# A two-layer graph network on one core: node transfers of 128 rows, LayerNorm statistics and row constants in PSUM

**Profiler page.** The page is one execution under the profiler, slowest core; times in us unless marked ns, Lnnn a source line. Parts: engine busy times, 40 slices in busy tenths (PEclk is TensorE's granted clock), DMA queues, the critical chain, the costliest instruction groups (busy, mean ns, idle before and its releaser), DMA issues.

```text
span 8587.5 us, 80134 instructions
## 1 busy us (share of the span) xinstructions
PE 5342.3 (62%) x15268; PEld 2661.7 (31%) x15268; DVE 3596.5 (42%) x4605; ACT 1768.1 (21%) x2866; POOL 6310.8 (73%) x6572
## 2 busy tenths in 40 slices
PE   6777777777777777777325555555555555555551
PEld 3333333333333333333212222222222222222220
DVE  5544454544445454444623333333333333333333
ACT  2111111111111111111102222222222222222220
POOL 2777777777777777777777777777777777777777
PEclk9655555555555555555555555555555555555555
DMA  2333333333333333333112222222222222222221
GB/s 75 92 90 90 90 91 91 92 90 90 90 90 92 91 92 90 90 90 92 43 42 78 78 79 77 77 77 79 78 77 77 77 80 78 77 77 79 78 78 43
DMA packets 480577, 695.77 MB, mean 81 GB/s; under 512 B 147672, under 2 KB 149364, under 8 KB 480304
## 3 DMA queue, kind: packets, MB, share of 16 engines
q1 hardware_dynamic: 265390, 480.09, 16.7%
q0 software_dynamic: 214592, 215.35, 12.2%
q10 hardware_dynamic: 578, 0.13, 0.0%
HBM read 373.59 MB, written 321.09 MB: 81 GB/s over the span
## 4 chain that ended last, share of the span: by engine, by line
POOL 60%; issue 27%; DMA 6%; PE 5%; DVE 1%; POOLq 1%; ACT 0%; ACTq 0%; DVEq 0%; SPq 0%
POOL got_sb L382 55%; DMA got_sb<-node_table,idx_sb 6%; PE psum L594 4%; POOL agg_sb L395 2%; POOL agg_sb L410 1%; POOL first_rows L403 1%; PE psum L574 0%; DVE idx_sb L819 0%; POOLq L191 0%; PE psum L563 0%; PE psum L590 0%; DMA b2n_row<-in_b2n 0%; DVE msg_sb L836 0%; DVE h_sb L750 0%; DVE sq_sb L752 0%
## 5 line engine op out<-in xcount | busy, mean ns | idle before, releaser
L382 POOL DMA_INDIRECT got_sb<-node_table,idx_sb x6256 | 5920.9, 946 | 2142.2 <-issue 1934.7
L594 PE MATMUL psum<-ident,got_sb 128*128 128x128 f32 x3128 | 870.7, 434 | 2130.9 <-DMA got_sb<-node_table,idx_sb 2130.9
L594 PEld LDWEIGHTS psum<-ident,got_sb 128*128 128x128 f32 x3128 | 559.8, 217 | 2808.1 <-issue 1480.1
L619 PE MATMUL psum<-hid_sb,W2e_sb 128*128 128x512 f32 x782 | 810.6, 1140 | 603.9 <-DVE hid_sb L762 603.9
L949 DVE TENSOR_TENSOR_SCAN held_sb<-psum,held_sb,eT_sb 128x512 f32<-128x512 f32 x390 | 500.5, 1283 | 1036.3 <-ACT eT_sb L522 1036.3
L956 DVE TENSOR_TENSOR hid_sb<-held_sb,psum 128x512 f32<-128x512 f32 x391 | 269.0, 688 | 1357.1 <-PE psum L594 1357.1
L594 PE MATMUL psum<-ident,run_sb 128*128 128x128 f32 x3128 | 829.3, 420 | 2.1 <-DVE run_sb L968 2.1
L615 PE MATMUL psum<-attr_sb,W1e_sb 64*128 64x512 f32 x782 | 808.8, 1136 | 4.9 <-DMA attr_sb<-in_attr_streams 4.9
L717 PE MATMUL psum<-act_sb,W_sb 128*128 128x512 f32 x782 | 748.7, 1061 | 0.1
L467 ACT ACTIVATE rows_sb<-psum 128x512 f32<-128x512 f32 x782 | 460.0, 588 | 1325.9 <-PE psum L594 1325.9
L528 ACT ACTIVATE act_sb<-hid_sb 128x512 f32<-128x512 f32 x391 | 246.0, 629 | 2184.4 <-DVE hid_sb L956 2184.4
(11 more groups left out here) (125 smaller groups left out, 3927.1 us busy)
## 6 DMA issues: line engine op xcount, KB each, us to landing
scan_rows<-rows_sb SPq DMA_DIRECT2D x782, 256.0 KB, 2.3
got_sb<-node_table,idx_sb POOLq DMA_INDIRECT x6256, 2.4
first_rows<-zeros SPq DMA_DIRECT2D x391, 256.0 KB, 2.1
held_in<-first_rows SPq DMA_DIRECT2D x391, 256.0 KB, 2.6
attr_sb<-in_attr_streams SPq DMA_DIRECT2D x391, 128.0 KB, 2.6
seg_sb<-same_row SPq DMA_DIRECT2D x1564, 1.0 KB
node_table<-agg_sb SPq DMA_DIRECT2D x10, 560.0 KB
agg_sb<-scan_rows,last_idx POOLq DMA_INDIRECT x200, 2.8
```

Of the source, the lines that this page charges most:

```text
L382: pool.indirect_dma_start(got_sb[k][:, (2 * j + s) * D:(2 * j + s + 1) * D], None, table, bass.IndirectOffsetOnAxis(ap=idx_sb[k][:, s * J ...
L594: last = pe.transpose(bank[b][:, j * P:(j + 1) * P], rows(j), ident[:, :])
L619: pe.matmul(bank[1][:, :], W2e_sb[:, :], hid_sb[:, :], start=True, stop=True).then_inc(e_mm, 1)
```

**Timings so far.**

| what | value |
|---|---|
| time, median of 3 runs | 8580.66 us |
| profiled execution, its own time | 8589.48 us |
| span of that execution | 8587.5 us |
| GpSimd (POOL) busy | 6310.8 us, 73% |
| TensorE (PE) busy | 5342.3 us, 62% |
| VectorE (DVE) busy | 3596.5 us, 42% |
| ScalarE (ACT) busy | 1768.1 us, 21% |
| chain that ended last | POOL 60%, issue 27%, DMA 6%, PE 5% |
| of it, gathers of the edge rows, L382 | 55% |
| gathers L395 and L410, scatters L403 | 2%, 2%, 1% |
| packets of the GpSimd (software) DMA queue | 214592 |

**Task.**

```python
h = maximum(_ln(x), 0)
# layer 0: edge-gated sum
x_t = leaky(h @ W1n + b1n) @ W2n + b2n
e_t = leaky(edge_attr @ W1e + b1e) @ W2e + b2e
agg = segment_sum(x_t[src] * e_t * dp_scale, dst)
out = h + agg * res_w
x = x + (_ln(out) * gamma + beta)
# layer 1: edge MLP and maximum
h = maximum(_ln(x), 0)
f = concatenate([h[dst], h[src] - h[dst]], -1)
m = relu(f @ W1 + b1) @ W2 + b2
out = segment_max(m, dst)                       # -inf where a node has no edge
x = x + where(isfinite(out), out, 0)
```

**Change tried.** The indirect DMAs of the node stages move 128 rows instead of 125 (three more partitions hold nodes that don't exist, with counts of zero, and rows of their own behind `first_rows`). Between the layers the sum and deviation of the LayerNorm lie in PSUM, as do copies of gamma, beta, the seam row and the coefficients; the squares are computed by ScalarE instead of VectorE. In the end stage the seam row and two rows of the plan are copied to PSUM, and the result is zeroed once, for all chunks, ahead of layer 1. The first node stage still uses `norm_chunk`.

```diff
-        agg_sb = sb("agg_sb", [NP, NC * D])
+        agg_sb = sb("agg_sb", [P, NC * D])
...
-        counts = sb("counts", [NP, NC])
-        plan = sb("plan", [NP, 10, NC])
+        counts = sb("counts", [P, NC])
+        plan = sb("plan", [P, 10, NC])
...
+        mid = bank[6][0:NP, :]
+        mid_sum, mid_sd, mid_seam = mid[:, 0:CH], mid[:, CH:2 * CH], mid[:, D:2 * D]
+        mid_gamma, mid_beta = mid[:, 2 * D:3 * D], mid[:, 3 * D:4 * D]
+        mid_coef = mid[:, 4 * D:4 * D + NC]
+        end = bank[7][0:NP, :]
+        end_seam, end_low, end_any = end[:, 0:D], end[:, D:D + NC], end[:, D + NC:D + 2 * NC]
...
-        last_idx = sb("last_idx", [NP, NC], I32)
-        first_idx = sb("first_idx", [NP, NC], I32)
+        last_idx = sb("last_idx", [P, NC], I32)
+        first_idx = sb("first_idx", [P, NC], I32)
...
                 pool.indirect_dma_start(first_rows, bass.IndirectOffsetOnAxis(ap=first_idx[:, c:c + 1].bitcast(U32), axis=0),
-                                        first_sb[0:NP, c * D:(c + 1) * D], None).then_inc(scattered, 16)
+                                        first_sb[:, c * D:(c + 1) * D], None).then_inc(scattered, 16)
...
+            def square_chunk(ch, d0):
+
+                act.wait_ge(n1_dve, d0 + 3)
+                act.activation(blocks(sq_sb, 0), blocks(h_sb, ch * CH), ACT.Square).then_inc(n1_act, 1)
+
+            def mid_deviation(d0):
+                act.wait_ge(n1_dve, d0 + 4)
+                act.activation(mid_sd, mid_sum, ACT.Sqrt, bias=eps_sb[0:NP, :], scale=1.0 / D).then_inc(n1_act, 1)
...
+            V.memset(first_sb[:, 2 * HC:NC * D], 0.0)
...
+            def mid_norm(ch, src_blocks, d0, a0, beside):
+
+                hc = blocks(h_sb, ch * CH)
+                D0, A0 = K1D * ch + d0, K1A * ch + a0
+                V.tensor_reduce(mid_sum, src_blocks, AX_X, ALU.add).then_inc(n1_dve, 1)
+                dve.wait_ge(n1_dve, D0 + 1)
+                V.tensor_scalar(mid_sum, mid_sum, 1.0 / D, None, ALU.mult).then_inc(n1_dve, 1)
+                dve.wait_ge(n1_dve, D0 + 2)
+                V.tensor_tensor(hc, src_blocks, over_d(mid_sum, 0), ALU.subtract).then_inc(n1_dve, 1)
+                beside()
+                dve.wait_ge(n1_act, A0 + 1)
+                V.tensor_reduce(mid_sum, blocks(sq_sb, 0), AX_X, ALU.add).then_inc(n1_dve, 1)
+                dve.wait_ge(n1_act, A0 + 2)
+                V.reciprocal(mid_sd, mid_sd).then_inc(n1_dve, 1)
+                dve.wait_ge(n1_dve, D0 + 5)
+                V.tensor_tensor(hc, hc, over_d(mid_sd, 0), ALU.mult).then_inc(n1_dve, 1)
...
+            dve.wait_ge(rows_ready, ST)
+            V.tensor_copy(mid_gamma, gamma_row[:, :]).then_inc(mid_ready, 1)
+            V.tensor_copy(mid_beta, beta_row[:, :]).then_inc(mid_ready, 1)
+            V.tensor_copy(mid_coef, coef_plan[0:NP, :]).then_inc(mid_ready, 1)
             dve.wait_ge(seam_in, 16)
+            V.tensor_copy(mid_seam, seam_row[:, :]).then_inc(mid_ready, 1)
...
-                    link(V.tensor_tensor(blocks(sq_sb, 0), over_d(span_plan, c0), over_c(seam_row), ALU.mult))
+                    link(V.tensor_tensor(blocks(sq_sb, 0), over_d(span_plan, c0), over_c(mid_seam), ALU.mult))
...
-                    link(V.tensor_tensor(ag, ag, over_d(coef_plan, c0), ALU.mult))
+                    link(V.tensor_tensor(ag, ag, over_d(mid_coef, c0), ALU.mult))
...
-                    norm_chunk(ch, ag, n1_dve, n1_act, K1D, N1_LN0, K1A, 0, lambda: n1_group(ch, 1))
+                    mid_norm(ch, ag, N1_LN0, 0, lambda: n1_group(ch, 1))
...
-                    link(V.tensor_tensor(hc, hc, over_c(gamma_row), ALU.mult))
+                    link(V.tensor_tensor(hc, hc, over_c(mid_gamma), ALU.mult))
...
-                    link(V.tensor_tensor(hc, hc, over_c(beta_row), ALU.add))
+                    link(V.tensor_tensor(hc, hc, over_c(mid_beta), ALU.add))
...
-                    norm_chunk(ch, xc, n1_dve, n1_act, K1D, N1_LN1, K1A, 1, lambda: n1_group(ch, 3))
+                    mid_norm(ch, xc, N1_LN1, 2, lambda: n1_group(ch, 3))
...
+            dve.wait_ge(n1_tp, NG)
+            V.memset(h_sb[:, :], 0.0).then_inc(end_ready, 1)
+            V.tensor_copy(end_low, low_plan[0:NP, :]).then_inc(end_ready, 1)
+            V.tensor_copy(end_any, any_plan[0:NP, :]).then_inc(end_ready, 1)
...
-                link2(V.tensor_tensor(sq, over_d(span_plan, c0), over_c(seam_row1), ALU.mult))
-                link2(V.tensor_tensor(sq, sq, over_d(low_plan, c0), ALU.add))
-                link2(V.memset(hc, 0.0))
+                link2(V.tensor_tensor(sq, over_d(span_plan, c0), over_c(end_seam), ALU.mult))
+                link2(V.tensor_tensor(sq, sq, over_d(end_low, c0), ALU.add))
...
-                link2(V.tensor_tensor(sq, sq, over_d(any_plan, c0), ALU.mult))
+                link2(V.tensor_tensor(sq, sq, over_d(end_any, c0), ALU.mult))
```

More of the change, by code:

```diff
@@ L47, in build @@
     H_LAST = HC - HT * (ST - 1)
-    assert NC * NP == N and NC % CH == 0 and CH == 5 * GB and HC * P == E
+    assert NC * NP == N and 2 * HC <= NC * D and NC % CH == 0 and CH == 5 * GB and HC * P == E
     assert D == 64 and EA == 32 and HN == 128 and ST % 2 == 1 and ST >= 5 and 0 < H_LAST <= HT
-    assert NC <= 128 and 2 * SE + N < 2 ** 24
+    assert NC <= 128 and 2 * SE + P * NC < 2 ** 24
     node_table = nc.dram_tensor("node_table", (N, D), F32, kind="Internal").ap()
@@ L55, in build @@
     scan_rows1 = nc.dram_tensor("scan_rows1", (2 * SE, D), F32, kind="Internal").ap()
-    first_rows = nc.dram_tensor("first_rows", (2 * SE + N, D), F32, kind="Internal").ap()
+    first_rows = nc.dram_tensor("first_rows", (2 * SE + P * NC, D), F32, kind="Internal").ap()
     same_row = nc.dram_tensor("same_row", (E,), BF16, kind="Internal").ap()
@@ L92, in build @@
         iota_i = sb("iota_i", [P, P], I32)
-        node_id_i = sb("node_id_i", [NP, NC], I32)
+        node_id_i = sb("node_id_i", [P, NC], I32)
         hot_hi = sb("hot_hi", [P, HT, NP], BF16)
         hot_lo = sb("hot_lo", [P, HT, NC], BF16)
-        counts = sb("counts", [NP, NC])
-        plan = sb("plan", [NP, 10, NC])
+        counts = sb("counts", [P, NC])
+        plan = sb("plan", [P, 10, NC])
         ends_plan, starts_plan, in1_plan, any_plan, span_plan, coef_plan, low_plan, t0_plan, t1_plan, ones_plan = \
             [plan[:, i, :] for i in range(10)]
-        row_sum = sb("row_sum", [NP, 1])
-        before_sb = sb("before_sb", [NP, 1])
-        last_idx = sb("last_idx", [NP, NC], I32)
-        first_idx = sb("first_idx", [NP, NC], I32)
+        mid = bank[6][0:NP, :]
[4 more added lines that the diff above has]
+        end_seam, end_low, end_any = end[:, 0:D], end[:, D:D + NC], end[:, D + NC:D + 2 * NC]
+        row_sum = sb("row_sum", [P, 1])
+        before_sb = sb("before_sb", [P, 1])
+        last_idx = sb("last_idx", [P, NC], I32)
+        first_idx = sb("first_idx", [P, NC], I32)
         seam_row = sb("seam_row", [NP, D])
@@ L109, in build @@
         ident = sb("ident", [P, P])
-        before = sb("before", [NP, NP])
+        before = sb("before", [P, P])
         sel01 = sb("sel01", [3, 2, D], BF16)
@@ L167, in build @@
         plan_step, before_mm, before_ready = sem("plan_step"), sem("before_mm"), sem("before_ready")
+        mid_ready, end_ready = sem("mid_ready"), sem("end_ready")
         seam_in, seam1_in = sem("seam_in"), sem("seam1_in")
@@ L199, in over_d @@
         def over_d(col, c0):
-            return col[:, c0:c0 + CH].unsqueeze(2).broadcast_to((NP, CH, D))
+            return col[0:NP, c0:c0 + CH].unsqueeze(2).broadcast_to((NP, CH, D))
         def over_c(row, n=CH):
-            return row[:, :].unsqueeze(1).broadcast_to((NP, n, D))
+            return row[0:NP, :].unsqueeze(1).broadcast_to((NP, n, D))
         def edge_order(ps):
@@ L363, in _ @@
             pool.affine_select(out=before[:, :], in_=before[:, :], compare_op=ALU.is_gt, fill=0.0, base=0,
-                               pattern=[[1, NP]], channel_multiplier=-1).then_inc(pool_ready, 1)
+                               pattern=[[1, P]], channel_multiplier=-1).then_inc(pool_ready, 1)
             pool.affine_select(out=sel01[:, :, :], in_=sel01[:, :, :], compare_op=ALU.not_equal, fill=0.5, base=0,
@@ L429, in deviation, with relu_chunk @@
                 act.activation(stat_sd[:, :], stat_sum[:, :], ACT.Sqrt, bias=eps_sb[0:NP, :], scale=1.0 / D).then_inc(act_sem, 1)
-            def relu_chunk(ch, dve_sem, d0, act_sem):
-                act.wait_ge(dve_sem, d0 + 7)
+            def square_chunk(ch, d0):
[4 more added lines that the diff above has]
+                act.activation(mid_sd, mid_sum, ACT.Sqrt, bias=eps_sb[0:NP, :], scale=1.0 / D).then_inc(n1_act, 1)
+            def relu_chunk(ch, dve_sem, d0, act_sem, normed=7):
+                act.wait_ge(dve_sem, d0 + normed)
                 act.activation(blocks(h_sb, ch * CH), blocks(h_sb, ch * CH), ACT.Relu).then_inc(act_sem, 1)
@@ L490, in _ @@
             act.wait_ge(before_mm, 1)
```

(50 more changed lines are left out.)

**Effect.** Faster: a run takes 1.0% less time than it did.

The changed kernel takes 8495.01 us (median of 4 runs, 8491.17 to 8496.18 us) against 8579.49 us before on the same chip: ratio 0.9897, 95% interval 0.988 to 0.9914. That is 84.5 us less. The profiled execution has a span of 8492.5 us against 8587.5 us.

The account below looks back on a forecast made before the run. GpSimd's 300 indirect DMAs were taken to bound both node stages: 375 us plus 14 us of stretching and waits makes 389 us instead of 482 us, 93 us less, so 8487 us, range 8474 to 8506 us.

Parts of the forecast that it names:

- GpSimd's preparation of the indirect DMAs sets the pace of both node stages: Both node stages: 300 indirect DMAs run almost back to back on GpSimd, together 482 us, forecast to fall to 389 us.
- The main cause is the row count: Node-stage indirect DMAs: 128 rows take 0.946 us, 125 rows 1.20 us undisturbed; at 1.25 us with issue, 300 take 375 us.
- The less likely case: Node-stage transfers: 1.20 us may belong to the tables, so only some stretching goes, about 8562 us; no separate chance given.
- an odd row count: Node-stage indirect DMAs: the odd count of 125 rows costs GpSimd a quarter of a microsecond a transfer.
- Stretching beside VectorE: Node stages: gathers begun during a VectorE operation with two SBUF operands take longer, 26 us over three groups, above 1.20 us each.
- the part that would be left: Node stages: additions, comparison with its product, predicated copy and maximum get no PSUM operand, leaving 10 us of stretching.
- VectorE stays behind the path: Between the layers: chunks need about 30 us each, the fifth ends about 175 us in, its scatters start at about 225 us.
- The strongest way to a slower kernel: Between the layers: squares through ScalarE and PSUM operands stretch a chunk beyond 60 us, about 8605 us; slower had chance 0.01.
- the 4 us left for waits among the scatters: Scatters between the layers: allowance of 4 us for waits between scatter groups, part of the 14 us added to 375 us.
- The single memset of 5.4 us is off the path: End stage: the single memset brings almost nothing itself, and the last chunk's tail is unchanged.
- moving the squares: Node stages: computing squares on ScalarE instead of VectorE brings almost nothing itself, as VectorE's chunks stay behind the path.

**Why the prediction was right.**

The kernel went from 8579.49 to 8495.01 us, 84.5 us less; 93 us less and 8487 us had been forecast, in a range of 8474 to 8506 us.

- **GpSimd's preparation of the indirect DMAs sets the pace of both node stages: right.** Its busy and issue time for the 300 transfers fell from 482 to 395 us. These 87 us account for the 84.5 us measured. The scatters never waited long for VectorE (1.2 us in all).
- **The main cause is the row count.** That 128 rows cost GpSimd a quarter of a microsecond less than 125 was read from two groups of the same trace, 0.946 against about 1.20 us. It is shown from both sides: with 125 rows put back in the changed kernel it took 8564.5 us, 70 us more by the ratios, and with 128 rows as the only change the kernel took 8521.4 us, 61 us less than the 8582.5 us of before on the same chip. The less likely case, that 1.20 us belongs to these tables and not to the rows, had been priced at 8562 us. It is refuted: in the same stage and from the same tables gathers of 120, 124 and 127 rows took 0.97, 1.28 and 2.54 us, and at the end, from one table, gathers of 125 and 128 rows took 1.20 and 0.94 us.
- **The reason was left open in the forecast, which spoke only of an odd row count.** It isn't oddness, and not the multiple of 16 that I took for it afterwards: the time follows the rows for each share, when the rows are split into k equal shares with k the largest divisor up to 16. 128 = 16 shares of 8, 125 = 5 shares of 25. The Trainium skill, "DMA: Bandwidth & Descriptors", section "Why a DMA increments its semaphore by 16 and not by 1", says that the ucode "picks the largest k ≤ 16 that divides both of those dim sizes" for the number of engines, where the sizes are those of the slowest dimension on either side. The durations of ten row counts agree with it. The section also has an exception for some direct copies, with shares rounded up; these indirect transfers don't follow that one, since 127 rows would then be no slower than 128.
- **Stretching beside VectorE: the mechanism right, the part that would be left too small.** A transfer that begins while VectorE works on two SBUF inputs waits for nearly the whole rest of that operation: a gather that began 0.10 us into a multiplication of 1.49 us took 2.21 us, and 0.94 us beside the same multiplication with one operand in PSUM. With the PSUM tiles moved to SBUF and nothing else changed, the kernel took 8526.5 us, 32 us more. The forecast had put all stretching of before at 26 us, counted above 1.20 us each; by that measure it was 27 us, and 30 us above what undisturbed transfers take. What would be left was put at 10 us, and that term failed: 20 us were left (305 us busy, 286 us undisturbed, both rounded). The operations that keep two SBUF inputs, the maximum, the additions and the comparison with its product above all, still caught 31 transfers.
- **The forecast took the stretching as fixed, and it isn't.** With 128 rows alone it grew from 30 to 41 us, because a shorter transfer comes round sooner and begins earlier inside the next VectorE operation. So the rows' own 76 us (71 us in undisturbed transfers, 5 us in waits among the scatters) showed as 65 us of GpSimd's time and 61 us of the kernel's. The PSUM operands with the squares on ScalarE then gained more than they would have at 125 rows: 22 us of GpSimd's busy time against 17 us, and by the kernel's time 27 us (from 8521.4 to the 8494 us that the changed kernel would take on that chip) against 18 us (from 8582.5 to 8564.5 us).
- **Where the 8 us between 8487 and 8495 went.** Busy plus issue is 395 us where 389 us had been forecast: nearly 10 us more stretching than allowed for, and 2 us because an undisturbed scatter of 128 rows takes 0.97 us, not the 0.946 us of a gather; against that, the 4 us left for waits among the scatters did not come, and rounding 1.246 us up to 1.25 us for each of 300 transfers had added over 1 us. The errors partly cancelled. The last 2 us are within the spread of the runs (8491 to 8496 us).
- **VectorE stays behind the path: right.** About 30 us a chunk had been forecast, and the end of its work at 175 us of the stage, with the last scatters starting at about 225 us. A chunk took 28 us (the first operation of one at 4171.42 us, of the next at 4199.42 us), its last group was ready at 4293.8 us, 174 us into the stage, and the 81st scatter began at 4355.05 us, at 235 us. So the shorter chunk brought nothing of itself. The strongest way to a slower kernel, a chunk stretched beyond 60 us by the way through ScalarE, was far off: VectorE waited 10.7 us for the squares, over all ten normalisations together.
- **The single memset of 5.4 us is off the path**, as forecast: it runs while GpSimd scatters, and the last chunk's tail after its gathers is the same six operations with 8.4 us of work.

No run has PSUM operands with the squares left on VectorE, but other runs tell what moving the squares is worth. Putting the statistics and constants back into SBUF cost 32 us, more than the 27 us that PSUM operands, squares and memset gained together. With 128 rows alone the ten squares on VectorE stretched ten gathers by 2.7 us in all, and with 128 rows but without PSUM operands the kernel that had its squares on ScalarE was 5 us slower than the one that had them on VectorE. So the second part of the gain is the PSUM operands', and moving the squares brought almost nothing of itself, as forecast.

**What to carry to other kernels.**

When GpSimd issues indirect DMAs back to back and sets the pace, choose the row count by its largest divisor up to 16 (ten row counts of gathers of 256-byte rows follow it here), and pad with rows that do no harm: three useless rows made the preparation of a transfer a fifth shorter. Then look at what VectorE does at the same time: an operand in PSUM doesn't speed VectorE up, but keeps it out of the way of GpSimd's DMA preparation. Price the two together, from where each transfer begins inside the neighbour's operation, since shortening a transfer moves that point.

**What the runs showed of the hardware.**

- **Two SBUF inputs on VectorE block the preparation of an indirect DMA, and the wait can be worked out.** Gathers of 128 rows that began 0.10, 0.40 and 1.09 us into an operation of 1.49 us took 2.21, 1.91 and 1.22 us instead of 0.94 us: what is left of the operation is waited for, less about 0.13 us. A gather that was under way when the operation began, or that began in its first 0.04 us, wasn't held up by it. Nor were gathers beside other operations: in the kernel with 128 rows alone twenty transfers began inside a reduction, which has one input, and lost 0.01 us at most, and a gather that began 0.29 us into the multiplication with one input in PSUM took 0.94 us. The longest gather of the changed kernel took 2.41 us, about 0.16 us more than this gives; why is open. The Trainium skill, "SBUF — State Buffer", section "Who interferes with whom", says that a VectorE instruction with two SBUF inputs contends with a GpSimd instruction that reads SBUF. The gathers here, which take their indices from SBUF, agree: 2.21 us beside the multiplication with two SBUF inputs, 0.94 us with one of them in PSUM. The same section reports `tensor_tensor` as not stalling DMA and infers as the reason that descriptor generation needs the write interface; for indirect DMAs the measurement decides, and they are stalled.
- **The interference depends on the period of the transfers.** The same VectorE work cost 30 us of stretching with transfers every 1.50 us and 41 us with transfers every 1.25 us. Where operations with two SBUF inputs follow each other every 1.52 us, the gathers fall in step with them at either length: begun 1.32 us in at 125 rows, 1.09 us in at 128.
- **A gather of 127 rows takes GpSimd 2.54 us, one of 128 rows 0.94 us**, and among the 127-row gathers there were also two waits of 3.8 us, seven transfers apart, which the trace puts down to nothing. Such waits, of 2.4 to 2.5 us, stood twice among the 125-row scatters, 39 transfers apart, and not among the 125-row gathers. Their cause stays open.
